# A dequantized linear layer whose weights come in as rows over ACT's queue and are added on PE

## The chip, the cores and the metric

The kernel runs on one core of one Trainium2 chip. The metric is the device time of one execution in microseconds, as the median of several runs. Engines are named as in the profile: PE does the matmuls, DVE and ACT elementwise work, POOL small setup work; SP only issues DMAs. The profile's granted clock is TensorE's, as a share of its full speed.

## The reference

`x` is 32 x 64 tokens of 1024 numbers. The layer's weight is a float matrix plus a weighted sum of 32 integer matrices; the bias is built in the same way.

```python
def _L0_cond_ref(x, weight, bias, scale, wq, wscale, wzp, bq, bscale, bzp):
    dW = jnp.einsum('i,ijk->jk', scale * wscale, wq.astype(f32)) + jnp.dot(scale, wzp.astype(f32))
    W = weight + dW
    db = jnp.einsum('i,ij->j', scale * bscale, bq.astype(f32)) + jnp.dot(scale, bzp.astype(f32))
    b = bias + db
    return jnp.einsum('bsi,oi->bso', x, W) + b
x = x + _L0_cond_ref(x, ...)
```

`wq` is 32 x 1024 x 1024 int32, 128 MiB; `x` and the output have 8 MiB each, `weight` 4 MiB.

## The kernel before

The 1024 output rows of the weight are worked off in 16 units (`UNITS`) of 64 rows (`H`). For one unit the 32 integer matrices are taken in eight steps (`NF`) of four matrices (`F`): a tile of 1 MiB holds, on 128 partitions, 32 row pairs for each of four matrices, and lies in one of five slots of `ring`. The float rows of the unit come into `stage`, on every fourth partition, all else in it being zero; POOL adds ones to the diagonal there (the residual x), twice 32 elements a partition, for even and odd rows.

DVE (L244) does one step per tile: `W = ring * coef_f + W`; in the first step of a unit `stage` stands in the place of `W`. `W` has two places, so that DVE can begin the next unit. At tile 4 of the first unit DVE also builds the rows of the bias (`bias_rows`, L225).

PE's `add_w` (L289) waits for all eight sums of a unit (`summed`) and adds the four groups of partitions with a matrix of zeros and ones (`fold`): four matmuls into `turn`, each for 32 partitions of the result. A float32 matmul is two instructions in the profile. ACT takes that to `folded` and adds the zero-point sum (`take_folded`, L422), PE turns it (`turn_w`, L298), ACT takes it to `WT` (`take_w`, L428), and PE multiplies x with it (L350: 32 matmuls a unit). ACT adds the bias, PE turns the products back, ACT takes them to `y`. In the last unit this is done in halves, with two matmuls ahead of it that only keep PE busy (`keep_warm`, L314), then `add_last` (L323).

Queues: SP issues x in four DMAs, then the 128 tiles of `wq` in order. A tile waits until DVE is done with the slot. Between tiles 5 and 6 of each unit SP issues the `stage` load of the next unit (L169); that of the first unit is issued by ACT (L402), behind three broadcasts of coefficients and ahead of the small loads for the bias, `bq_rows` (32 rows of 4 KB, on partitions 0 to 31 of `W`) among them. When the tiles are issued, SP stores the finished seven eighths of the output, and the rest in four pieces at the end. All engines wait on semaphores written out by hand in the order of the code.

Of the kernel before, what the change touches and what calls it, by code (L numbers as in the profile page):

```python
# [13 lines left out]
F = 4  # L14
G = P // F
BANK = 512
# [4 lines left out]
def cond_linear_residual(nc: bass.Bass, x, scale, wq, wscale, bq, bscale, zp, weight, bias, out):  # L21
# [7 lines left out]
    SLOT = 2 * IN  # L29
# [3 lines left out]
    assert Q == 4 and N % F == 0 and TT % X_TILE == 0 and NF > RING and H == 2 * G  # L33
# [8 lines left out]
    with ctx:  # L42
# [16 lines left out]
        fold = sb("fold", [P, G])  # L59
# [20 lines left out]
        stage_loaded = sem("stage_loaded")  # L80
# [3 lines left out]
        stage_zeroed = sem("stage_zeroed")  # L84
# [26 lines left out]

        b_rows = W[0:N + 1, 1, 0:OUT]
        bq_rows = W[0:N, 1, OUT:2 * OUT].bitcast(I32)

# [30 lines left out]
        def last_w_turned(s):  # L145
            return turn[:, 2 + (UNITS - 1 + s) % 2, 0:BANK // 2].rearrange("k (j r c) -> k j r c", r=2, c=G)

        def last_WT(s):
            return WT[:, (UNITS - 1) % 2, s * KT // 2:(s + 1) * KT // 2, :].rearrange("k j (c r) -> k j r c", r=2)

        def paired_rows(rows):
            return rows.rearrange("(c r) k -> c (r k)", r=2)

        @block.sync
        def _(sp):
            for i in range(TT // X_TILE):
                sp.dma_start(y[:, i * X_TILE:(i + 1) * X_TILE, :], x_rows[:, i * X_TILE:(i + 1) * X_TILE, :]  # L157
                             ).then_inc(x_loaded[i], 16)
            for t in range(UNITS * NF):
                u, i = t // NF, t % NF  # L160
                if t >= RING:
                    sp.wait_ge(summed, t - RING + 1)
                sp.dma_start(ring[:, t % RING, :],  # L163
                             wq[i:N:NF, u * H:(u + 1) * H, :].rearrange("a (c r) k -> c a (r k)", r=2)
                             ).then_inc(tile_loaded[t % RING], 16)
                if i == RING and u + 1 < UNITS:

                    sp.wait_ge(summed, u * NF + 1)
                    sp.dma_start(stage[0:P:F, :], paired_rows(weight[(u + 1) * H:(u + 2) * H, :])  # L169
                                 ).then_inc(stage_loaded, 16)  # L170


            sp.wait_ge(banks_free, (UNITS - 2) * PAIRS)
            sp.dma_start(out_rows[:, :, 0:(NB - 1) * P], y[:, :, 0:(NB - 1) * P]).then_inc(stored, 16)
            for q in range(Q):
                sp.wait_ge(banks_free, (UNITS - 1) * PAIRS + q + 1)
                sp.dma_start(out_rows[:, q * QT:(q + 1) * QT, (NB - 1) * P:],
                             y[:, q * QT:(q + 1) * QT, (NB - 1) * P:]).then_inc(stored, 16)
            sp.wait_ge(stored, 16 * (1 + Q))

        @block.gpsimd
        def _(pool):
            nc.gpsimd.memset(stage[:, :], 0.0).then_inc(stage_zeroed, 1)
            nc.gpsimd.memset(ident[:, :], 0.0).then_inc(zeroed, 1)
            nc.gpsimd.memset(pick[:, :, :], 0.0).then_inc(zeroed, 1)
            pool.wait_ge(zeroed, 2)
# [6 lines left out]
            pool.wait_ge(picked, F)  # L193
            for u in range(UNITS):
                pool.wait_ge(stage_loaded, 16 * (u + 1))
                for r in range(2):
                    at = r * IN + u * H + r
                    diag = stage[:, at:at + H - 1:2]
                    nc.gpsimd.tensor_tensor(diag, diag, pick[:, 0, :], ALU.add).then_inc(resid_added, 1)  # L199

        @block.vector
        def _(dve):
            dve.wait_ge(picked, F)
            nc.vector.reduce_sum(fold[:, :], pick[:, :, :].rearrange("p a c -> p c a"), axis=AX.X).then_inc(setup, 1)
# [4 lines left out]
            dve.wait_ge(setup, 4)  # L209
# [10 lines left out]
            def bias_rows():  # L220
                dve.wait_ge(bias_loaded, 5 * 16)
                nc.vector.memset(b_coef[N:N + 1, :], 1.0).then_inc(b_rows_ready, 1)  # L222
                nc.vector.tensor_copy(zp_colf[:, :], zp_col[:, :]).then_inc(setup, 1)  # L223
                dve.wait_ge(setup, 6)
                nc.vector.tensor_scalar(b_rows[0:N, :], bq_rows[:, :], bscale_col[:, 0:1], zp_colf[:, 0:1],  # L225
                                        ALU.mult, ALU.add).then_inc(b_rows_ready, 1)

            for t in range(UNITS * NF):
                u, i = t // NF, t % NF
                part = W[:, u % 2, :]  # L230
                if i == 0:
                    dve.wait_ge(resid_added, 2 * (u + 1))
                    if u == 1:

                        dve.wait_ge(b_done, 1)
                    if u >= 2:

                        dve.wait_ge(w_added, u - 1)
                if t == RING - 1:
                    bias_rows()  # L240
                dve.wait_ge(tile_loaded[t % RING], 16 * (t // RING + 1))  # L241
                if i:
                    dve.wait_ge(summed, t)  # L243
                nc.vector.scalar_tensor_tensor(  # L244
                    out=part, in0=ring[:, t % RING, :], scalar=coef_f[:, i:i + 1],
                    in1=part if i else stage[:, :], op0=ALU.mult, op1=ALU.add).then_inc(summed, 1)

            dve.wait_ge(w_added, UNITS + 1)
            dve.wait_ge(setup, 6)
# [9 lines left out]
        def _(pe):  # L259
# [19 lines left out]
            pe.wait_ge(setup, 1)  # L279

            def add_w(u):


                pe.wait_ge(summed, (u + 1) * NF)
                if u >= 2:
                    pe.wait_ge(w_folded, u - 1)
                for j in range(4):
                    rows = W[:, u % 2, j % 2 * IN:(j % 2 + 1) * IN].rearrange("p (m h k) -> p h m k", h=2, k=P)
                    mm = nc.tensor.matmul(turn[j * G:(j + 1) * G, u % 2, :], fold[:, :], rows[:, j // 2, :, :],  # L289
                                          start=True, stop=True)  # L290
                mm.then_inc(w_added, 1)
# [17 lines left out]
            def keep_warm():  # L309

                pe.wait_ge(summed, UNITS * NF - 1)
# [4 lines left out]
            def add_last():  # L316
                u = UNITS - 1
                pe.wait_ge(summed, UNITS * NF)
                for s in range(2):
                    pe.wait_ge(w_folded, u - s)  # L320
                    for j in range(4):
                        rows = W[:, u % 2, j % 2 * IN:(j % 2 + 1) * IN].rearrange("p (m h k) -> p h m k", h=2, k=P)
                        mm = nc.tensor.matmul(last_added(s)[j * G:(j + 1) * G, :], fold[:, :],  # L323
                                              rows[:, j // 2, 2 * s:2 * s + 2, :], start=True, stop=True)
                    mm.then_inc(w_added, 1)
# [15 lines left out]
            for u in range(UNITS - 1):  # L341

                pe.wait_ge(WT_ready, u + 1)
                for b in range(PAIRS):
                    if u >= 2:
                        pe.wait_ge(banks_free, (u - 2) * PAIRS + b + 1)
                    for k in range(KT):
                        for h in range(2):
                            at = (2 * b + h) * BANK
                            mm = nc.tensor.matmul(acc[h * H:(h + 1) * H, bank(u, b), :], WT[:, u % 2, k, :],  # L350
                                                  xT[:, k, at:at + BANK], start=(k == 0), stop=(k == KT - 1))
                    mm.then_inc(bank_done, 1)
                if u + 2 == UNITS:
                    keep_warm()
# [19 lines left out]
            for q in range(Q):  # L374

                pe.wait_ge(banks_free, (UNITS - 3 if q < PAIRS else UNITS - 2) * PAIRS + q % PAIRS + 1)
                for k in range(KT):
                    if q == 0 and k == KT // 2:
                        pe.wait_ge(half_ready, 1)
                    for h in range(2):  # L380
                        at = q * BANK + h * (BANK // 2)
                        mm = nc.tensor.matmul(acc[h * H:(h + 1) * H, last_bank(q), 0:BANK // 2],  # L382
                                              WT[:, (UNITS - 1) % 2, k, :], xT[:, k, at:at + BANK // 2],
# [7 lines left out]
        def _(act):  # L391
# [9 lines left out]
            act.wait_ge(stage_zeroed, 1)  # L401
            act.dma_start(stage[0:P:F, :], paired_rows(weight[0:H, :])).then_inc(stage_loaded, 16)  # L402
# [13 lines left out]
            act.wait_ge(setup, 5)  # L416
# [73 lines left out]
```

## Time and profile before

| | |
|---|---|
| time, median of 3 runs | 383.11 us (383.08 to 383.27) |
| profiled execution, its own time | 382.98 us |
| its span, first to last instruction | 380.8 us |
| moved by DMA | 155.63 MB, 98.6% of 16 engines' span in SP's queue |
| granted clock of TensorE, mean | 0.928 |

The span is what the profile's views divide up; the 2.2 us between it and the execution's time lie outside of them. Shares of busy time are means over the span; the chain that ended last goes back from the last instruction to what released each piece of work.

### The profile page before, as it was taken

How to read it: one execution, taken by the hardware profiler on the slowest of the kernel's cores; microseconds unless marked ns; L12 is line 12 of the kernel's file. 1: busy time of each engine (PE TensorE's matmuls, PEld its weight loads, DVE VectorE, ACT ScalarE, POOL GpSimd, SP SyncE). 2: the span in 40 equal slices, each digit the busy share in tenths (PEclk: the TensorE clock that was granted, in tenths of full speed). 3: DMA queues.
4: the chain of work that ended last, by engine and by line, in shares of the span. 5: the costliest groups of instructions: out<-in, count | busy, mean ns of one | idle time of the engine just before them, and what ended most of it. 6: DMA issues, size and time to landing. Idle time of an engine off the chain costs nothing.

```text
span 380.8 us, 3916 instructions
## 1 busy us (share of the span) xinstructions
PE 306.2 (80%) x1612; PEld 126.1 (33%) x1612; DVE 306.4 (80%) x146; ACT 74.8 (20%) x114; POOL 33.1 (9%) x44
## 2 busy tenths in 40 slices
PE   0981349997979798897979797969789696969996
PEld 0870313333324242333333232314232232323363
DVE  0018998998999898989899998989898989989701
ACT  1682010301212121203030211202121203021210
POOL 3000002010020202020202001020202020100000
PEclk9997557998989989898989899999999999999999
DMA  7999999999999999999999999999999999999994
GB/s 253 432 383 422 423 420 422 422 420 420 422 420 421 422 421 422 422 419 424 419 420 421 421 422 421 421 422 419 422 419 422 423 419 422 421 422 422 417 409 134
DMA packets 24595, 155.63 MB, mean 409 GB/s; under 512 B 3041, under 2 KB 5089, under 8 KB 7170
## 3 DMA queue, kind: packets, MB, share of 16 engines
q1 hardware_dynamic: 23904, 154.94, 98.6%
q10 hardware_dynamic: 674, 0.45, 0.4%
q8 instruction: 13, 0.21, 0.2%
q14 instruction: 4, 0.03, 0.0%
HBM read 146.99 MB, written 8.39 MB: 408 GB/s over the span
## 4 chain that ended last, share of the span: by engine, by line
DMA 69%; DVE 23%; PE 5%; issue 1%; SPq 1%; DVEq 0%; ACT 0%; ACTq 0%
DMA ring<-_itok_Bx4096x_dram 69%; DVE W L244 23%; PE acc L382 4%; SPq L163 1%; SPq L157 1%; PE acc L369 0%; PE turn L323 0%; PE acc L305 0%; ACT yT L461 0%; PE turn L334 0%; DVE y L256 0%; DVEq L241 0%; DVEq L243 0%; DVE zp_colf L223 0%; DVE b_coef L222 0%
## 5 line engine op out<-in xcount | busy, mean ns | idle before, releaser
L244 DVE SCALAR_TENSOR_TENSOR W<-ring,coef_f,W 128x2048 f32<-128x2048 int32 x112 | 263.4, 2352 | 23.8 <-DMA ring<-_itok_Bx4096x_dram 13.3
L350 PE MATMUL acc<-xT,WT 128*64 128x512 f32 x960 | 212.0, 600 | 4.6 <-ACT WT L428 4.6
L350 PEld LDWEIGHTS acc<-xT,WT 128*64 128x64 f32 x960 | 68.8, 138 | 138.4 <-issue 131.2
L433 ACT ACTIVATE yT<-acc,b_col 128x512 f32<-128x512 f32 x30 | 20.6, 687 | 189.8 <-PE acc L350 189.8
L199 POOL TENSOR_TENSOR stage<-stage,pick 128x32 f32<-128x32 f32 x32 | 29.9, 954 | 299.8 <-DMA stage<-in_L_cond_weight_dram 299.8
L289 PE MATMUL turn<-W,fold 128*32 128x512 f32 x120 | 23.4, 862 | 40.5 <-DVE W L244 40.5
L244 DVE SCALAR_TENSOR_TENSOR W<-ring,coef_f,stage 128x2048 f32<-128x2048 int32 x16 | 37.6, 2352 | 11.6 <-DMA ring<-_itok_Bx4096x_dram 11.6
L267 PE MATMUL turn<-ident,y 128*128 128x128 f32 x128 | 17.9, 295 | 11.6 <-DMA y<-in_x_dram 10.8
L305 PE MATMUL acc<-ident,yT 128*128 128x128 f32 x120 | 22.7, 321 | 0.0
L305 PEld LDWEIGHTS acc<-ident,yT 128*128 128x128 f32 x120 | 16.3, 165 | 18.5 <-issue 17.6
L422 ACT ACTIVATE folded<-turn,zp_sum 128x512 f32<-128x512 f32 x15 | 10.3, 687 | 54.2 <-PE turn L289 54.2
L289 PEld LDWEIGHTS turn<-W,fold 128*32 128x32 f32 x120 | 2.6, 119 | 52.8 <-DVE W L244 45.7
L267 PEld LDWEIGHTS turn<-ident,y 128*128 128x128 f32 x128 | 15.4, 152 | 13.9 <-issue 9.8
L411 ACT COPY xT<-turn 128x1024 f32<-128x1024 f32 x16 | 15.8, 1013 | 6.8 <-PE turn L267 6.5
L438 ACT COPY y<-acc 128x512 f32<-128x512 f32 x30 | 16.2, 600 | 0.0
L382 PE MATMUL acc<-xT,WT 128*64 128x256 f32 x128 | 14.5, 381 | 0.0
L298 PE MATMUL turn<-ident,folded 128*128 128x128 f32 x60 | 12.6, 348 | 2.2 <-ACT folded L422 2.2
L256 DVE COPY y<-acc 128x256 f32<-128x256 f32 x4 | 1.7, 425 | 14.8 <-PE acc L369 14.8
L275 PE MATMUL acc<-b_coef,W 33*64 33x1 f32 x64 | 3.6, 243 | 11.4 <-DVE W L225 11.4
L207 DVE TENSOR_TENSOR coef<-scale_all,wscale_all 128x32 f32<-128x32 f32 x1 | 0.2, 195 | 15.4 <-DMA zp_all<-in__lenS_dram 15.4
L428 ACT COPY WT<-turn 128x512 f32<-128x512 f32 x15 | 9.4, 627 | 14.3 <-PE turn L298 14.3
L298 PEld LDWEIGHTS turn<-ident,folded 128*128 128x128 f32 x60 | 8.7, 182 | 6.6 <-ACT folded L422 6.0
(35 smaller groups left out, 31.8 us busy)
## 6 DMA issues: line engine op xcount, KB each, us to landing
ring<-_itok_Bx4096x_dram SPq DMA_DIRECT2D x128, 1024.0 KB, 10.6
y<-in_x_dram SPq DMA_DIRECT2D x4, 2048.0 KB, 15.8
out_dram<-y SPq DMA_DIRECT2D x1, 7168.0 KB, 25.4
stage<-in_L_cond_weight_dram SPq DMA_DIRECT2D x15, 256.0 KB, 10.0
out_dram<-y SPq DMA_DIRECT2D x4, 256.0 KB, 3.1
stage<-in_L_cond_weight_dram ACTq DMA_DIRECT2D x1, 256.0 KB, 19.6
W<-in_itok_Bx_dram ACTq DMA_DIRECT2D x1, 128.0 KB
scale_all<-in_condB_scale_dram ACTq DMA_DIRECT2D x1, 16.0 KB, 9.1
```

Source lines behind the costliest of these rows:

```text
L199: nc.gpsimd.tensor_tensor(diag, diag, pick[:, 0, :], ALU.add).then_inc(resid_added, 1)
L244: nc.vector.scalar_tensor_tensor(out=part, in0=ring[:, t % RING, :], scalar=coef_f[:, i:i + 1], in1=part if i else stage[:, :], op0=ALU.mu ...
L267: mm = nc.tensor.transpose(x_turn(t)[:, k * P:(k + 1) * P], y[:, t, k * P:(k + 1) * P], ident[:, :])
L289: mm = nc.tensor.matmul(turn[j * G:(j + 1) * G, u % 2, :], fold[:, :], rows[:, j // 2, :, :], start=True, stop=True)
L298: mm = nc.tensor.transpose(turn[:, 2 + u % 2, m * P:(m + 1) * P], folded[:, m * P:(m + 1) * P], ident[:, :])
L305: mm = nc.tensor.transpose(acc[:, bank(u, b), t * P:(t + 1) * P], yT[:, b, t * P:(t + 1) * P], ident[:, :])
L350: mm = nc.tensor.matmul(acc[h * H:(h + 1) * H, bank(u, b), :], WT[:, u % 2, k, :], xT[:, k, at:at + BANK], start=(k == 0), stop=(k == KT - 1))
L382: mm = nc.tensor.matmul(acc[h * H:(h + 1) * H, last_bank(q), 0:BANK // 2], WT[:, (UNITS - 1) % 2, k, :], xT[:, k, at:at + BANK // 2], star ...
L411: nc.scalar.copy(xT[:, :, t * P:(t + 1) * P], x_turn(t).rearrange("k (j p) -> k j p", p=P)).then_inc(xT_ready, 1)
L422: nc.scalar.activation(folded[:, :], turn[:, u % 2, :], ACT.Identity, bias=zp_sum[:, 0:1]).then_inc(w_folded, 1)
L433: nc.scalar.activation(yT[:, b, :], acc[:, bank(u, b), :], ACT.Identity, bias=b_col[:, u:u + 1]).then_inc(yT_ready, 1)
L438: nc.scalar.copy(y_bank(u, b), as_bank(u, b)).then_inc(banks_free, 1)
```

## The change

- The float rows of a unit are loaded as they lie: 64 rows of 4 KB into a new buffer `wgt`, on partitions 0 to 63. ACT issues each load, the next unit's right behind its instruction that writes `folded`. `stage` and its memset are gone.
- POOL adds the diagonal with one instruction of 64 x 64.
- DVE's first step of a unit is a multiplication, `W = ring * coef_f`; it waits for no load of weights.
- PE adds the weights: `begin_add` starts each of the four sums of a unit with a matmul of `selected` (which picks even or odd rows) and `wgt`, ahead of the wait for `summed`; `add_groups` goes on with what `add_w` did.
- `keep_warm` moves into `add_last`, behind the `begin_add` of the last unit.
- `WT` has one place for two. `b_rows` moves from `W` to `yT`, and DVE no longer waits for `b_done`.
- The sizes are written in terms of `R`, the rows in a partition; with R = 2 they are as before (F = 4, G = C = 32, S = 1), and the last tile is still loaded and added in one piece.

```diff
+R = 2
+F = P * R // H
 G = P // F
+C = 32
+S = C // G
...
-        stage = sb("stage", [P, SLOT])
+        wgt = sb("wgt", [H, IN])
-        WT = sb("WT", [P, 2, KT, H])
+        WT = sb("WT", [P, KT, H])
...
-        b_rows = W[0:N + 1, 1, 0:OUT]
-        bq_rows = W[0:N, 1, OUT:2 * OUT].bitcast(I32)
+        b_rows = yT[0:N + 1, :, :].rearrange("p s f -> p (s f)")
+        bq_rows = b_rows[0:N, :].bitcast(I32)
...
-                if i == RING and u + 1 < UNITS:
-
-                    sp.wait_ge(summed, u * NF + 1)
-                    sp.dma_start(stage[0:P:F, :], paired_rows(weight[(u + 1) * H:(u + 2) * H, :])
-                                 ).then_inc(stage_loaded, 16)
...
             for u in range(UNITS):
-                pool.wait_ge(stage_loaded, 16 * (u + 1))
-                for r in range(2):
-                    at = r * IN + u * H + r
-                    diag = stage[:, at:at + H - 1:2]
-                    nc.gpsimd.tensor_tensor(diag, diag, pick[:, 0, :], ALU.add).then_inc(resid_added, 1)
+                pool.wait_ge(wgt_loaded, 16 * (u + 1))
+                diag = wgt[:, u * H:(u + 1) * H]
+                nc.gpsimd.tensor_tensor(diag, diag, ident[0:H, 0:H], ALU.add).then_inc(resid_added, 1)
...
+                    if i == 0:
+                        nc.vector.tensor_scalar(part, ints, coef_f[:, i:i + 1], None, ALU.mult).then_inc(summed, 1)
+                    else:
+                        dve.wait_ge(summed, t)
+                        nc.vector.scalar_tensor_tensor(out=part, in0=ints, scalar=coef_f[:, i:i + 1], in1=part,
+                                                       op0=ALU.mult, op1=ALU.add).then_inc(summed, 1)
...
+            def begin_add(u, to, m0, m1):
+
+                for j in range(4):
+                    nc.tensor.matmul(to[j * C:(j + 1) * C, :], selected[:, j % 2, :],
+                                     every_other(wgt[:, :], j // 2)[:, m0:m1, :], start=True, stop=False)
...
             def add_w(u):
-                pe.wait_ge(summed, (u + 1) * NF)
+                pe.wait_ge(resid_added, u + 1)
                 if u >= 2:
                     pe.wait_ge(w_folded, u - 1)
+                begin_add(u, turn[:, u % 2, :], 0, KT // 2)
+                pe.wait_ge(summed, (u + 1) * NF)
+                add_groups(u, turn[:, u % 2, :], 0, KT // 2)
...
+            def add_last():
+                u = UNITS - 1
+                pe.wait_ge(resid_added, UNITS)
+                pe.wait_ge(w_folded, u)
+                for h in range(2):
+                    begin_add(u, last_added(h), 2 * h, 2 * h + 2)
+
+                pe.wait_ge(summed, UNITS * NF + LAST_STEPS - 2)
                 pe.wait_ge(banks_free, (UNITS - 3) * PAIRS + 1)
                 for k in range(2):
                     nc.tensor.matmul(acc[:, last_bank(0), :], xT[:, k, 0:P], xT[:, k, 0:BANK], start=True, stop=True)
...
-            act.wait_ge(stage_zeroed, 1)
-            act.dma_start(stage[0:P:F, :], paired_rows(weight[0:H, :])).then_inc(stage_loaded, 16)
+            act.dma_start(wgt[:, :], unit_rows(0)).then_inc(wgt_loaded, 16)
...
                 nc.scalar.activation(folded[:, :], turn[:, u % 2, :], ACT.Identity,
                                      bias=zp_sum[:, 0:1]).then_inc(w_folded, 1)
 
+                act.dma_start(wgt[:, :], unit_rows(u + 1)).then_inc(wgt_loaded, 16)
```

## Rows read from the trace of the kernel before

**Rows 1.** The page: busy time of each engine, and GB/s in 40 equal slices.
```profile
PE 306.2 (80%) x1612; PEld 126.1 (33%) x1612; DVE 306.4 (80%) x146; ACT 74.8 (20%) x114; POOL 33.1 (9%) x44
...
GB/s 253 432 383 422 423 420 422 422 420 420 422 420 421 422 421 422 422 419 424 419 420 421 421 422 421 421 422 419 422 419 422 423 419 422 421 422 422 417 409 134
```
**Rows 2.** The page: the chain that ended last, shares of the span by engine.
```profile
DMA 69%; DVE 23%; PE 5%; issue 1%; SPq 1%; DVEq 0%; ACT 0%; ACTq 0%
```
**Rows 3.** The chain in order of time, 109 to 133 us: start, us, what.
```profile
109.44 10.02 DMA ring<-_itok_Bx4096x_dram
...
119.49 2.36 DVE W L244
...
121.86 10.73 DMA ring<-_itok_Bx4096x_dram
```
**Rows 4.** Windows of two units: length, busy time of each engine, PEclk, DMA share, GB/s.
```profile
91.50:132.60 41.10, 36.22 (x172) 13.53 (x176) 37.62 (x16) 7.32 (x12) 4.50 (x4) 0.92 1.01 420
298.10:339.10 41.00, 33.41 (x172) 11.92 (x176) 37.63 (x16) 7.30 (x12) 4.01 (x4) 1.00 1.01 421
```
**Rows 5.** Timeline of PE: three of 15 additions; start, us, and idle time before it.
```profile
72.06 1.06 PE L289 MATMUL turn<-W,fold 128*32 128x512 f32 x8
...
173.58 1.94 PE L289 MATMUL turn<-W,fold 128*32 128x512 f32 x8 [2.13 <-DVE W L244]
...
318.49 1.06 PE L289 MATMUL turn<-W,fold 128*32 128x512 f32 x8 [3.28 <-DVE W L244]
```
**Rows 6.** Timeline, 340 to 360 us: the last two units on ACT and PE.
```profile
340.13 0.69 ACT L422 ACTIVATE folded<-turn,zp_sum 128x512 f32<-128x512 f32 x1 [3.71 <-PE turn L289]
...
341.56 0.63 ACT L428 COPY WT<-turn 128x512 f32<-128x512 f32 x1 [0.75 <-PE turn L298]
...
342.24 13.95 PE L350 MATMUL acc<-xT,WT 128*64 128x512 f32 x64 [0.28 <-ACT WT L428]
...
356.35 1.98 PE L314 MATMUL acc<-xT 128*128 128x512 f32 x4 [0.16 <-DVE W L244]
...
358.81 1.07 PE L323 MATMUL turn<-W,fold 128*32 128x256 f32 x16 [0.47 <-DVE W L244]
```
**Rows 7.** DMA queues, 20.0 to 20.5 us: packets, MB, share of 16 engines (q10 ACT's).
```profile
q10 hardware_dynamic: 10, 0.08, 38.8%
q1 hardware_dynamic: 5, 0.08, 38.2%
```
**Rows 8.** DMA queues, 31 to 36 us (q1 is SP's queue).
```profile
DMA packets 291, 2.12 MB, mean 424 GB/s; under 512 B 32, under 2 KB 32, under 8 KB 32
...
q1 hardware_dynamic: 291, 2.12, 101.8%
```
**Rows 9.** DMA queues, 25.5 to 27.5 us.
```profile
DMA packets 105, 0.58 MB, mean 291 GB/s; under 512 B 18, under 2 KB 18, under 8 KB 50
...
q1 hardware_dynamic: 55, 0.45, 79.2%
q10 hardware_dynamic: 50, 0.13, 22.0%
```
**Rows 10.** DMA queues, 24.0 to 25.5 us.
```profile
q1 hardware_dynamic: 80, 0.57, 90.6%
q10 hardware_dynamic: 80, 0.00, 3.7%
```
**Rows 11.** Groups of instructions: busy us, mean ns of one, idle before them.
```profile
L244 DVE SCALAR_TENSOR_TENSOR W<-ring,coef_f,stage 128x2048 f32<-128x2048 int32 x16 | 37.6, 2352 | 11.6 <-DMA ring<-_itok_Bx4096x_dram 11.6
L199 POOL TENSOR_TENSOR stage<-stage,pick 128x32 f32<-128x32 f32 x32 | 29.9, 954 | 299.8 <-DMA stage<-in_L_cond_weight_dram 299.8
...
L225 DVE TENSOR_SCALAR W<-W,bscale_col,zp_colf 32x1024 f32<-32x1024 int32 x1 | 0.8, 799 | 0.0
```
**Rows 12.** Timeline of the start: ACT's issue of a weight load, DVE's first step.
```profile
2.56 0.53 ACTq L402 DMA_DIRECT2D stage<-in_L_cond_weight_dram  x1
...
28.88 2.35 DVE L244 SCALAR_TENSOR_TENSOR W<-ring,coef_f,stage 128x2048 f32<-128x2048 int32 x1 [7.60 <-DMA ring<-_itok_Bx4096x_dram]
```

More of the change, by code:

```diff
@@ L13 @@
 H = P // 2
-F = 4
+R = 2
+F = P * R // H
 G = P // F
+C = 32
+S = C // G
 BANK = 512
@@ L28, in cond_linear_residual @@
     NB = OUT // P
-    SLOT = 2 * IN
+    SLOT = R * IN
+    W_PLACES = 2
+    LAST_STEPS = R // 2
     NF = N // F
@@ L32, in cond_linear_residual @@
     PAIRS = Q // 2
-    assert Q == 4 and N % F == 0 and TT % X_TILE == 0 and NF > RING and H == 2 * G
+    assert Q == 4 and N % F == 0 and TT % X_TILE == 0 and H == R * G and R % 2 == 0
     x_rows = x.rearrange("b s k -> (b s) k").rearrange("(p t) k -> p t k", t=TT)
@@ L50, in cond_linear_residual @@
         xT = sb("xT", [P, KT, TOK])
-        W = sb("W", [P, 2, SLOT])
-        stage = sb("stage", [P, SLOT])
+        W = sb("W", [P, W_PLACES, SLOT])
+        wgt = sb("wgt", [H, IN])
         folded = sb("folded", [P, BANK])
-        WT = sb("WT", [P, 2, KT, H])
+        WT = sb("WT", [P, KT, H])
         yT = sb("yT", [P, 2, BANK])
@@ L58, in cond_linear_residual @@
         pick = sb("pick", [P, F, G])
-        fold = sb("fold", [P, G])
+        fold = sb("fold", [P, S, C])
+        selected = sb("selected", [H, 2, C])
         group = sb("group", [P, F])
@@ L79, in cond_linear_residual @@
         x_loaded = [sem(f"x_loaded{i}") for i in range(TT // X_TILE)]
-        stage_loaded = sem("stage_loaded")
+        tail_loaded = sem("tail_loaded")
+        wgt_loaded = sem("wgt_loaded")
         coefs_loaded = sem("coefs_loaded")
         bias_loaded = sem("bias_loaded")
-        stage_zeroed = sem("stage_zeroed")
         zeroed = sem("zeroed")
@@ L145, in last_w_turned, with unit_rows, every_other, sums_of @@
         def last_w_turned(s):
-            return turn[:, 2 + (UNITS - 1 + s) % 2, 0:BANK // 2].rearrange("k (j r c) -> k j r c", r=2, c=G)
+            return turn[:, 2 + (UNITS - 1 + s) % 2, 0:BANK // 2].rearrange("k (j r c) -> k j r c", r=R, c=G)
         def last_WT(s):
-            return WT[:, (UNITS - 1) % 2, s * KT // 2:(s + 1) * KT // 2, :].rearrange("k j (c r) -> k j r c", r=2)
-        def paired_rows(rows):
-            return rows.rearrange("(c r) k -> c (r k)", r=2)
+            return WT[:, s * KT // 2:(s + 1) * KT // 2, :].rearrange("k j (c r) -> k j r c", r=R)
+        def unit_rows(u):
+            return weight[u * H:(u + 1) * H, :]
+        def every_other(rows, h):
+            return rows.rearrange("p (m h k) -> p h m k", h=2, k=P)[:, h, :, :]
+        def sums_of(u, r):
+            return W[:, u % W_PLACES, r * IN:(r + 1) * IN]
         @block.sync
@@ L162, in _ @@
                     sp.wait_ge(summed, t - RING + 1)
-                sp.dma_start(ring[:, t % RING, :],
-                             wq[i:N:NF, u * H:(u + 1) * H, :].rearrange("a (c r) k -> c a (r k)", r=2)
-                             ).then_inc(tile_loaded[t % RING], 16)
-                if i == RING and u + 1 < UNITS:
-                    sp.wait_ge(summed, u * NF + 1)
-                    sp.dma_start(stage[0:P:F, :], paired_rows(weight[(u + 1) * H:(u + 2) * H, :])
-                                 ).then_inc(stage_loaded, 16)
+                src = wq[i:N:NF, u * H:(u + 1) * H, :]
+                if t + 1 < UNITS * NF:
+                    sp.dma_start(ring[:, t % RING, :], src.rearrange("a (c r) k -> c a (r k)", r=R)
+                                 ).then_inc(tile_loaded[t % RING], 16)
+                else:
+                    for r in range(0, R, 2):
+                        sp.dma_start(ring[:, t % RING, r * IN:(r + 2) * IN],
+                                     src.rearrange("a (c h r) k -> h c a (r k)", h=R // 2, r=2)[r // 2, :, :, :]
+                                     ).then_inc(tail_loaded if r else tile_loaded[t % RING], 16)
             sp.wait_ge(banks_free, (UNITS - 2) * PAIRS)
@@ L182, in _ @@
         def _(pool):
-            nc.gpsimd.memset(stage[:, :], 0.0).then_inc(stage_zeroed, 1)
             nc.gpsimd.memset(ident[:, :], 0.0).then_inc(zeroed, 1)
             nc.gpsimd.memset(pick[:, :, :], 0.0).then_inc(zeroed, 1)
-            pool.wait_ge(zeroed, 2)
+            nc.gpsimd.memset(fold[:, :, :], 0.0).then_inc(zeroed, 1)
+            pool.wait_ge(zeroed, 3)
             nc.gpsimd.affine_select(out=ident[:, :], in_=ident[:, :], compare_op=ALU.not_equal, fill=1.0,
@@ L192, in _ @@
                                         base=-a, pattern=[[-F, G]], channel_multiplier=1).then_inc(picked, 1)
-            pool.wait_ge(picked, F)
+            pool.wait_ge(ident_ready, 1)
             for u in range(UNITS):
-                pool.wait_ge(stage_loaded, 16 * (u + 1))
-                for r in range(2):
-                    at = r * IN + u * H + r
-                    diag = stage[:, at:at + H - 1:2]
-                    nc.gpsimd.tensor_tensor(diag, diag, pick[:, 0, :], ALU.add).then_inc(resid_added, 1)
+                pool.wait_ge(wgt_loaded, 16 * (u + 1))
+                diag = wgt[:, u * H:(u + 1) * H]
+                nc.gpsimd.tensor_tensor(diag, diag, ident[0:H, 0:H], ALU.add).then_inc(resid_added, 1)
         @block.vector
@@ L203, in _ @@
             dve.wait_ge(picked, F)
-            nc.vector.reduce_sum(fold[:, :], pick[:, :, :].rearrange("p a c -> p c a"), axis=AX.X).then_inc(setup, 1)
+            dve.wait_ge(zeroed, 3)
+            for s in range(S):
+                nc.vector.reduce_sum(fold[:, s, s * G:(s + 1) * G], pick[:, :, :].rearrange("p a c -> p c a"),
+                                     axis=AX.X).then_inc(setup, 1)
+            dve.wait_ge(ident_ready, 1)
+            nc.vector.tensor_copy(selected[:, :, :].rearrange("p e (s c) -> p (e s) c", c=G),
+                                  ident[0:H, 0:H].rearrange("p (c r) -> p r c", r=R)).then_inc(setup, 1)
             nc.vector.reduce_sum(group[:, :], pick[:, :, :], axis=AX.X).then_inc(setup, 1)
@@ L208, in _ @@
             nc.vector.tensor_tensor(zp_terms[:, :], scale_all[:, :], zp_all[:, :], ALU.mult).then_inc(setup, 1)
-            dve.wait_ge(setup, 4)
+            dve.wait_ge(setup, S + 4)
             nc.vector.tensor_scalar(coef_f[:, :], coef[:, 0:NF], group[:, 0:1], None, ALU.mult).then_inc(coef_ready, 1)
@@ L223, in bias_rows @@
                 nc.vector.tensor_copy(zp_colf[:, :], zp_col[:, :]).then_inc(setup, 1)
-                dve.wait_ge(setup, 6)
+                dve.wait_ge(setup, S + 6)
                 nc.vector.tensor_scalar(b_rows[0:N, :], bq_rows[:, :], bscale_col[:, 0:1], zp_colf[:, 0:1],
@@ L229, in _ @@
                 u, i = t // NF, t % NF
[L230 to L238, printed above, removed]
+                if i == 0 and u >= W_PLACES:
+                    dve.wait_ge(w_added, u - W_PLACES + 1)
                 if t == RING - 1:
                     bias_rows()
[L241 to L246, printed above, removed]
+                last = t + 1 == UNITS * NF
+                for r in range(0, R, 2) if last else [0]:
+                    cols = slice(r * IN, (r + 2) * IN) if last else slice(0, SLOT)
+                    part, ints = W[:, u % W_PLACES, cols], ring[:, t % RING, cols]
+                    if r:
+                        dve.wait_ge(tail_loaded, 16)
+                    else:
+                        dve.wait_ge(tile_loaded[t % RING], 16 * (t // RING + 1))
+                    if i == 0:
+                        nc.vector.tensor_scalar(part, ints, coef_f[:, i:i + 1], None, ALU.mult).then_inc(summed, 1)
+                    else:
+                        dve.wait_ge(summed, t)
+                        nc.vector.scalar_tensor_tensor(out=part, in0=ints, scalar=coef_f[:, i:i + 1], in1=part,
+                                                       op0=ALU.mult, op1=ALU.add).then_inc(summed, 1)
             dve.wait_ge(w_added, UNITS + 1)
-            dve.wait_ge(setup, 6)
+            dve.wait_ge(setup, S + 5)
             nc.vector.tensor_scalar(last_folded(1), last_added(1), zp_sum[:, 0:1], None, ALU.add).then_inc(half_folded, 1)
@@ L278, in _, with add_groups @@
             pe.wait_ge(xT_ready, TT)
-            pe.wait_ge(setup, 1)
+            pe.wait_ge(setup, S + 1)
+            def begin_add(u, to, m0, m1):
+                for j in range(4):
+                    nc.tensor.matmul(to[j * C:(j + 1) * C, :], selected[:, j % 2, :],
+                                     every_other(wgt[:, :], j // 2)[:, m0:m1, :], start=True, stop=False)
+            def add_groups(u, to, m0, m1):
+                for s in range(S):
+                    for j in range(4):
+                        mm = nc.tensor.matmul(to[j * C:(j + 1) * C, :], fold[:, s, :],
+                                              every_other(sums_of(u, j % 2 * S + s), j // 2)[:, m0:m1, :],
+                                              start=False, stop=(s == S - 1))
+                mm.then_inc(w_added, 1)
             def add_w(u):
-                pe.wait_ge(summed, (u + 1) * NF)
+                pe.wait_ge(resid_added, u + 1)
                 if u >= 2:
                     pe.wait_ge(w_folded, u - 1)
[L287 to L291, printed above, removed]
+                begin_add(u, turn[:, u % 2, :], 0, KT // 2)
+                pe.wait_ge(summed, (u + 1) * NF)
+                add_groups(u, turn[:, u % 2, :], 0, KT // 2)
             def turn_w(u):
@@ L307, in turn_back @@
                 mm.then_inc(y_turned, 1)
-            def keep_warm():
-                pe.wait_ge(summed, UNITS * NF - 1)
+            def add_last():
[5 more added lines that the diff above has]
+                pe.wait_ge(summed, UNITS * NF + LAST_STEPS - 2)
                 pe.wait_ge(banks_free, (UNITS - 3) * PAIRS + 1)
@@ L314, in keep_warm @@
                     nc.tensor.matmul(acc[:, last_bank(0), :], xT[:, k, 0:P], xT[:, k, 0:BANK], start=True, stop=True)
[L316 to L325, printed above, removed]
+                pe.wait_ge(summed, UNITS * NF + LAST_STEPS - 1)
+                for h in range(2):
+                    add_groups(u, last_added(h), 2 * h, 2 * h + 2)
             def turn_last():
@@ L349, in _ @@
                             at = (2 * b + h) * BANK
-                            mm = nc.tensor.matmul(acc[h * H:(h + 1) * H, bank(u, b), :], WT[:, u % 2, k, :],
+                            mm = nc.tensor.matmul(acc[h * H:(h + 1) * H, bank(u, b), :], WT[:, k, :],
                                                   xT[:, k, at:at + BANK], start=(k == 0), stop=(k == KT - 1))
                     mm.then_inc(bank_done, 1)
-                if u + 2 == UNITS:
-                    keep_warm()
                 if u + 2 < UNITS:
@@ L382, in _ @@
                         mm = nc.tensor.matmul(acc[h * H:(h + 1) * H, last_bank(q), 0:BANK // 2],
-                                              WT[:, (UNITS - 1) % 2, k, :], xT[:, k, at:at + BANK // 2],
+                                              WT[:, k, :], xT[:, k, at:at + BANK // 2],
                                               start=(k == 0), stop=(k == KT - 1))
@@ L415, in _ @@
             act.wait_ge(b_taken, 1)
-            act.wait_ge(setup, 5)
+            act.wait_ge(setup, S + 5)
             def take_folded(u):
@@ L423, in take_folded @@
                                      bias=zp_sum[:, 0:1]).then_inc(w_folded, 1)
+                act.dma_start(wgt[:, :], unit_rows(u + 1)).then_inc(wgt_loaded, 16)
             def take_w(u):
                 act.wait_ge(w_turned, u + 1)
-                nc.scalar.copy(WT[:, u % 2, :, :].rearrange("k j (c r) -> k j r c", r=2),
-                               turn[:, 2 + u % 2, :].rearrange("k (j r c) -> k j r c", r=2, c=G)).then_inc(WT_ready, 1)
+                nc.scalar.copy(WT[:, :, :].rearrange("k j (c r) -> k j r c", r=R),
+                               turn[:, 2 + u % 2, :].rearrange("k (j r c) -> k j r c", r=R, c=G)).then_inc(WT_ready, 1)
             def take_product(u, b):
```

## The prediction

> **What bounds the kernel now.** I read the page's busy shares first: PE and DVE are both busy for 80% of the span, and in the 40 slices the DMA engines move 417 to 424 GB/s from the fourth to the 38th [rows 1]. So three resources are candidates, and the chain that ended last decides: 69% of it is the DMA that fills `ring`, 23% the DVE step that reads it [rows 2]. In order of time the chain is one picture again and again: a tile lands 10.02 us after its slot was freed, DVE takes 2.36 us, the next tile of that slot starts [rows 3]. Five slots go round in 10.02 + 2.36 + 0.05 = 12.43 us, 2.49 us a tile. Is that the rate of the engines or the round trip of a slot? Where the 256 KB of a `stage` load stand in the queue too, the landing takes 10.73 us [rows 3]: it grows by 0.7 us, about what 256 KB cost at 421 GB/s (0.62 us). A landing that grows with the bytes ahead of it is time in a queue. The windows of two units say the same: 41.0 us, DMA share 1.01, 421 GB/s, while DVE is busy for 37.6 us of them [rows 4]. So the 16 DMA engines set the pace, DVE is 8% behind, and PE waits 2.1 to 3.3 us per unit for the sums [rows 5]. At the end come DVE's last step, the addition on PE and the last products [rows 6].
>
> The sum is made against the profiled execution: 382.98 us, of which 380.8 us are span; the median of the runs is 383.11 us. Two versions can be told apart from about 0.2%, 0.77 us.
>
> **The load of the weights.** Bytes and count don't change: 16 loads of 256 KB, all ahead of the last tile. What changes is the queue, the row (64 packets of 4 KB for 32 of 8 KB) and the place: partitions 0 to 63 side by side, where `stage` took every fourth of 128. Since the DMA engines set the pace, their price counts in full, from the first load on.
>
> The trace has both kinds of load on ACT's queue. The first `stage` load ran beside x: 10 packets of 8 KB in half a microsecond took 38.8% of 16 engines, 0.31 us each, and the five 16 KB packets of SP's queue 0.61 us each [rows 7]. That is the ordinary price: 259 packets of 8 KB (291 less 32 small ones) in 101.8% of 16 x 5 us are 0.314 us each [rows 8]. So ACT's queue as such costs nothing. The other kind is `bq_rows`: 32 rows of 4 KB on 32 adjacent partitions, between 25.5 and 27.5 us. There SP's 55 packets of 8 KB took 79.2% of 32 us, 0.46 us each, ACT's 32 of 4 KB (with 18 small ones) 0.22 us each, where half of 0.314 is 0.157, and the rate fell to 291 GB/s [rows 9]. The tiny loads just ahead are not the cause: 80 small packets on ACT's queue between 24 and 25.5 us took 3.7%, and SP's 0.57 MB took 90.6% of 24 us, 38 us per MB, as in the ordinary stretch (81.4 us for 2.12 MB) [rows 8, 10]. So 4 KB rows on adjacent low partitions stretched themselves and the ring's packets beside them.
>
> The new load is this kind, twice as long: 64 rows over 16 engines are four packets each. Lower bound: no stretch, as in rows 7, 0. Upper bound: the 2 us lost (424 - 291) x 2 us = 266 KB, 0.63 us, for 32 packets; twice that is 1.25 us a load [rows 8, 9]. Between: a pair of one ring packet and one row took (0.46 - 0.31) + (0.22 - 0.16) = 0.21 us too long, four pairs 0.84 us. I take 0.84: the nearest row is `bq_rows`, and the edges of a load, which the 2 us include, aren't doubled in a longer one. 16 x 0.84 = 13.4 us; the ends are 0 and 20 us.
>
> The Trainium skill has a rule that speaks against this place too: "SBUF — State Buffer", Door 1: The DMA port swizzle, says that what counts is how many of 16 ports the partitions reach, that 0 to 63 reach only eight, as 0 to 31 do, and that 1 MiB went at 196 GB/s there and at 328 GB/s over all 128. By it, a load that alone takes twice its 0.62 us adds some 10 us in all and the kernel would take 393 us (an estimate from that page of the Trainium skill). The trace agrees with the rule in kind, the stretch at `bq_rows`, and makes it dearer [rows 9].
>
> **DVE.** The first step of a unit becomes a multiplication of 128x2048. The nearest row is the TENSOR_SCALAR of `bias_rows`, 0.80 us for 1024 elements; the step now takes 2.352 us [rows 11]. So it lies between 0.80 and 2.35 us, and I take 1.6, twice the row: 0.75 us a unit. It is worth nothing while the tile it waits for isn't there: DVE stood idle ahead of these steps for 11.6 us in all, on the ring's DMA [rows 11]. The wait for `resid_added` that goes ended behind that DMA as well. The work that hides it is the ring's stream; if that were faster, DVE would be next, 37.6 us of 41.0.
>
> **PE.** `begin_add` puts four matmuls (eight instructions) ahead of the wait for the sums. The like eight took 1.06 us in one unit and 1.94 us in another [rows 5]. PE idles there for 2.1 to 3.3 us, in one unit (72.06 us) not at all; there it comes late by 1 to 2 us, and the next user of that place in `W` is a unit away. So nothing, and with the cover gone 1.1 us a unit. In the last unit eight shorter matmuls go in ahead of the two warming ones. Now PE ends its products at 342.24 + 13.95 = 356.19 us, the warming runs from 356.35 for 1.98 us, and the addition starts at 358.81, just behind DVE [rows 6]. With 1.07 us more (the 16 instructions of L323) the warming would end at 359.4, 0.5 us late. But the last weight load now falls into the last unit (ACT issues it after `folded`), so the sums come 0.62 us and more later against PE: nothing, at worst 0.5 us.
>
> `begin_add` also waits for POOL, and POOL for the load. ACT issues it at 340.1 us or, at worst, behind `folded` at 340.8; PE asks at 356.2 [rows 6]. 15 us hold a landing of 10.73 us and POOL's addition (0.95 us mean, one instead of two) [rows 3, 11]. Later than that, and PE waits, then the sums.
>
> **ACT, SP, POOL, start.** ACT's issue takes 0.53 us [rows 12]; behind it stands the copy to `WT`, which waits 0.75 us for PE anyway [rows 6]. SP loses 15 issues. `WT` with one place costs no wait: PE turns the next weights only behind the products that read the old ones. At the start POOL's memset of `stage` goes and the first load issues earlier, but DVE's first step waits for the ring until 28.88 us [rows 12]; `b_rows` in `yT` is the same load.
>
> Sum: 382.98 + 13.4 = 396.4 us.
>
> **Rivals.** *Clean half rate:* the load takes twice its 0.62 us and delays nothing beyond. For it: the direction of rows 9. Against: there ring packets grew too. 16 x 0.62 = 9.9, 392.9 us. (It is what the Trainium skill's rule above, of "SBUF — State Buffer", Door 1, would make of the load.) *Full scaling:* 1.25 us a load, 403.0 us; for it the measured loss, against it the edges. *No change:* 64 adjacent partitions, unlike 32, don't stretch, or something else caused the dip at 26 us; for it rows 7. 383.0 us. *Faster:* the slot's round trip is the bound, not the engines. Then the shorter DVE step counts: at most 1.55 us in one of eight steps, 8 tiles per unit, five slots: 1.55 / 5 = 0.31 us a unit, 5 us, 378.0 us. It decides if the landing stays at 10.0 us when DVE frees a slot earlier; rows 3 and the share of 1.01 speak against. *PE late in the last unit:* 0.5 us, up to 2 if the granted clock is down there, 383.5 to 385 us.
>
> **Chances.** Forecast 0.32, its own range 388 to 400 (0.3 to 1.06 us a load); half rate 0.23; full scaling 0.14; no change 0.17; faster 0.08; PE late 0.06, half of it too small to be told. So faster 0.08, same 0.20, slower 0.72. The range takes in no change and most of the way to full scaling: 382.5 to 402.
>
> **What would show it.** In the changed kernel's DMA view: ACT's queue with 15 more loads of 256 KB, and in the stretches behind each `folded` a rate below 420 GB/s, ring packets over 0.314 us, a landing above 11 us; windows of two units of 42.7 us with the DMA share still near 1. DVE's first step below 2.35 us and its idle time up. PE's adding no later behind DVE than now. Wrong if two units still take 41.0 us (the load doesn't stretch) or less (slot round trip), or if the time is lost at PE or behind the last tile.

## The result, and the profile after

The changed kernel takes 399.66 us (median of six runs, 398.99 to 400.33), the kernel before 383.19 us beside it: 1.0429 times as long, 95% interval 1.0416 to 1.0443. 16.5 us were lost; 13.4 were forecast, and 399.66 lies near the upper end of the range of 382.5 to 402. That range took in no change as well, so the forecast is held here by what it said would be seen: the dips, the late tiles and the longer units. The profiled execution took 399.55 us, its span 397.8.

The page of the changed kernel: GB/s in 40 slices, and the two queues (q1 SP's, q10 ACT's).

```profile
GB/s 265 425 339 420 422 396 402 415 378 422 369 420 378 422 377 421 376 419 389 411 414 384 421 373 422 377 419 382 422 377 419 409 395 420 385 420 376 418 413 141
...
q1 hardware_dynamic: 23184, 151.00, 95.2%
q10 hardware_dynamic: 1906, 4.38, 3.9%
```

Where [rows 1] stayed between 417 and 424 GB/s, about every second slice now dips, down to 369; a unit is about two slices long. The bytes are the same (155.65 MB, 155.63 before). Windows of two units of the changed kernel (length, PE, PEld, DVE, ACT, POOL, PEclk, DMA share, GB/s):

```profile
91.00:134.00 43.00, 38.16 (x188) 13.97 (x186) 35.27 (x17) 7.31 (x12) 0.63 (x2) 0.92 1.01 399
289.60:332.80 43.20, 37.93 (x188) 13.69 (x189) 35.49 (x16) 7.31 (x12) 4.82 (x2) 0.92 1.01 401
```

Against 41.0 to 41.1 us in [rows 4] two units are about 2.1 us longer, at the same DMA share of 1.01: the DMA engines aren't idle, their packets take longer. DVE has less to do than before (35.3 for 37.6 us). In which microseconds it happens is seen in one unit: ACT's issue and POOL's addition in the timeline, then windows of 1 us.

```profile
333.91 0.47 ACTq L453 DMA_DIRECT2D wgt<-in_L_cond_weight_dram  x1
...
341.28 0.31 POOL L212 TENSOR_TENSOR wgt<-wgt,ident 64x64 f32<-64x64 f32 x1 [18.33 <-DMA wgt<-in_L_cond_weight_dram]
```

```profile
337.00:338.00 1.00, 1.00 (x8) 0.36 (x6) 0.87 (x2) 0.00 (x0) 0.00 (x0) 1.00 1.06 422
338.00:339.00 1.00, 1.00 (x6) 0.29 (x4) 1.00 (x1) 0.00 (x0) 0.00 (x0) 1.00 1.02 279
339.00:340.00 1.00, 1.00 (x8) 0.36 (x6) 1.00 (x1) 0.00 (x0) 0.00 (x0) 1.00 1.02 274
340.00:341.00 1.00, 1.00 (x8) 0.36 (x6) 0.18 (x1) 0.00 (x0) 0.00 (x0) 1.00 1.00 328
341.00:342.00 1.00, 1.00 (x6) 0.29 (x4) 0.13 (x1) 0.00 (x0) 0.31 (x1) 1.00 1.00 418
```

Three windows at 279, 274 and 328 GB/s, and on both sides of them the usual rate. The queues in these three microseconds:

```profile
DMA packets 160, 0.88 MB, mean 294 GB/s; under 512 B 28, under 2 KB 28, under 8 KB 77
...
q1 hardware_dynamic: 95, 0.68, 76.5%
q10 hardware_dynamic: 65, 0.20, 24.7%
```

It is the picture of [rows 9]: 0.68 MB are 83 ring packets (12 of the 95 are small ones), and 76.5% of 48 us, three microseconds of 16 engines, over 83 are 0.44 us each, for 0.31 in [rows 8]; 49 rows of 4 KB (with 16 small packets) took 24.7% of 48 us, 0.24 us each. The chain in order of time shows the ring's tiles late: 11.74 us where the load is in the way, for 10.73 us in [rows 3], and 10.03 us, as there, where it isn't.

```profile
308.66 11.74 DMA ring<-_itok_Bx4096x_dram
...
322.80 10.03 DMA ring<-_itok_Bx4096x_dram
```

DVE's two kinds of step, to be held against [rows 11] (busy us, mean ns, idle before them), behind them the other seven steps of a unit in the kernel before, and PE ahead of the last addition, against [rows 6]:

```profile
L267 DVE SCALAR_TENSOR_TENSOR W<-ring,coef_f,W 128x2048 f32<-128x2048 int32 x112 | 263.5, 2353 | 56.7 <-DMA ring<-_itok_Bx4096x_dram 48.2
...
L264 DVE TENSOR_SCALAR W<-ring,coef_f 128x2048 f32<-128x2048 int32 x16 | 20.6, 1287 | 12.7 <-DMA ring<-_itok_Bx4096x_dram 12.4
```

```profile
L244 DVE SCALAR_TENSOR_TENSOR W<-ring,coef_f,W 128x2048 f32<-128x2048 int32 x112 | 263.4, 2352 | 23.8 <-DMA ring<-_itok_Bx4096x_dram 13.3
```

```profile
372.18 1.07 PE L307 MATMUL turn<-wgt,selected 64*32 64x256 f32 x16
373.27 1.98 PE L353 MATMUL acc<-xT 128*128 128x512 f32 x4
375.73 1.07 PE L314 MATMUL turn<-W,fold 128*32 128x256 f32 x16 [0.47 <-DVE W L267]
```

The multiplication saves 1.07 us a step, 17.0 us in 16 steps, and none of it shortens the time: DVE's idle time ahead of its steps went from 35.4 us (23.8 and the 11.6 of [rows 11]) to 69.4, by those 17 us and by the 17.0 by which the span grew. PE still waits 0.47 us for DVE at the end.

### The profile page after: what moved, and what is told of

Read it like the earlier page. It is cut to its first block, busy times and chain, and to the rows that moved or that the text cites. A ratio compares the mean times of both kernels' runs of the same rounds, so it can differ in the third digit from the quotient of the medians.

```text
span 397.8 us, 4173 instructions
## 1 busy us (share of the span) xinstructions
PE 329.9 (83%) x1748; PEld 135.1 (34%) x1748; DVE 289.5 (73%) x147; ACT 74.9 (19%) x114; POOL 16.6 (4%) x28
## 2 busy tenths in 40 slices
DMA packets 25108, 155.65 MB, mean 391 GB/s; under 512 B 3041, under 2 KB 5089, under 8 KB 8194
## 4 chain that ended last, share of the span: by engine, by line
DMA 73%; DVE 20%; PE 5%; SPq 1%; issue 1%; ACT 0%; DVEq 0%; ACTq 0%
DMA ring<-_itok_Bx4096x_dram 73%; DVE W L267 19%; PE acc L411 4%; SPq L179 0%; SPq L171 0%; DVE W L264 0%; PE acc L398 0%; PE turn L314 0%; PE acc L339 0%; ACT yT L491 0%; PE turn L365 0%; DVE y L278 0%; DVEq L266 0%; DVE zp_colf L243 0%; DVE b_coef L242 0%
## 5 line engine op out<-in xcount | busy, mean ns | idle before, releaser
L381 PE MATMUL acc<-xT,WT 128*64 128x512 f32 x960 | 214.4, 605 | 2.3 <-ACT WT L458 2.2
L314 PE MATMUL turn<-W,fold 128*32 128x512 f32 (+1 forms) x136 | 22.9, 757 | 37.2 <-DVE W L267 37.2
L264 DVE TENSOR_SCALAR W<-ring,coef_f 128x2048 f32<-128x2048 int32 x16 | 20.6, 1287 | 12.7 <-DMA ring<-_itok_Bx4096x_dram 12.4
L212 POOL TENSOR_TENSOR wgt<-wgt,ident 64x64 f32<-64x64 f32 x16 | 15.1, 941 | 345.8 <-DMA wgt<-in_L_cond_weight_dram 345.8
L339 PE MATMUL acc<-ident,yT 128*128 128x128 f32 x120 | 26.8, 365 | 0.0
L339 PEld LDWEIGHTS acc<-ident,yT 128*128 128x128 f32 x120 | 19.5, 190 | 16.9 <-issue 16.9
L289 PEld LDWEIGHTS turn<-ident,y 128*128 128x128 f32 x128 | 17.4, 165 | 14.3 <-issue 10.5
L307 PE MATMUL turn<-wgt,selected 64*32 64x512 f32 (+1 forms) x136 | 17.9, 602 | 0.0
L332 PE MATMUL turn<-ident,folded 128*128 128x128 f32 x60 | 14.2, 382 | 2.0 <-ACT folded L450 2.0
L297 PE MATMUL acc<-b_coef,yT 33*64 33x1 f32 x64 | 3.6, 243 | 10.0 <-DVE yT L245 10.0
## 6 DMA issues: line engine op xcount, KB each, us to landing
ring<-_itok_Bx4096x_dram SPq DMA_DIRECT2D x128, 1024.0 KB, 11.6
```

What stands on the lines that cost most here:

```text
L212: nc.gpsimd.tensor_tensor(diag, diag, ident[0:H, 0:H], ALU.add).then_inc(resid_added, 1)
L264: nc.vector.tensor_scalar(part, ints, coef_f[:, i:i + 1], None, ALU.mult).then_inc(summed, 1)
L289: mm = nc.tensor.transpose(x_turn(t)[:, k * P:(k + 1) * P], y[:, t, k * P:(k + 1) * P], ident[:, :])
L307: nc.tensor.matmul(to[j * C:(j + 1) * C, :], selected[:, j % 2, :], every_other(wgt[:, :], j // 2)[:, m0:m1, :], start=True, stop=False)
L314: mm = nc.tensor.matmul(to[j * C:(j + 1) * C, :], fold[:, s, :], every_other(sums_of(u, j % 2 * S + s), j // 2)[:, m0:m1, :], start=False, ...
L339: mm = nc.tensor.transpose(acc[:, bank(u, b), t * P:(t + 1) * P], yT[:, b, t * P:(t + 1) * P], ident[:, :])
```

## The experiments

All times stand beside runs of the kernel before on the same chip; the ratio is to it.

**Place or queue?** `spread64` moves the rows of `wgt`, nothing else (`selected` and the diagonal are read from the same columns of `ident`, and `begin_add` contracts over 128 partitions, the unused ones zero).

```diff
-        wgt = sb("wgt", [H, IN])
+        wgt = sb("wgt", [P, IN])
...
+        wgt_rows = wgt[0:P:2, :]
+        at_row = ident[:, 0:P:2]
...
-                act.dma_start(wgt[:, :], unit_rows(u + 1)).then_inc(wgt_loaded, 16)
+                act.dma_start(wgt_rows, unit_rows(u + 1)).then_inc(wgt_loaded, 16)
```

> The changed kernel, with its 64 weight rows on every second partition (0, 2, ..., 126) instead of 0 to 63; ACT's queue, rows of 4 KB, begin_add and the multiplication stay. Theory 'place' (the loss is the rows' place, partitions 0 to 63, which collide with the ring's packets): 382.5 to 384 us, no stretch of 1 us where the load lands, rate near 420 GB/s throughout. Rival 'queue' (two queues at a time, or rows of 4 KB, cost the time): 399 us as in the changed kernel. Rival 'PE' (begin_add or the wait for it costs the time): 399 us too.

383.18 us, ratio 1.0005 (0.9996 to 1.0014). The whole loss is gone with the place. The window of two units has its old length and rate again:

```profile
297.70:338.80 41.10, 36.71 (x184) 12.76 (x184) 35.55 (x17) 7.29 (x12) 2.51 (x2) 0.96 1.01 421
```

Two units' loads stand in that window, 4 KB rows on ACT's queue. So neither that queue, nor the rows' size, nor `begin_add`, nor POOL's addition costs the time by itself.

**Which place?** `mid64` puts the rows on 64 adjacent partitions, only 32 further up.

```diff
+        wgt_rows = wgt[H // 2:H // 2 + H, :]
+        at_row = ident[:, H // 2:H // 2 + H]
```

> As spread64, but the 64 rows on the adjacent partitions 32 to 95. Theory 'halves' (a load is slow where it stays within the partitions 0 to 63; one that straddles both halves is not): 382.5 to 385 us. Rival 'neighbours' (adjacent partitions as such collide): 397 to 400 us. Rival 'queue': 399 us.

383.21 us, 1.0007 (0.9997 to 1.0017). Adjacency as such costs nothing: partitions 32 to 95 are free (383.21 us), 0 to 63 cost 16.5 us. No run put the rows on 64 to 127. The Trainium skill's "SBUF — State Buffer", Door 1: The DMA port swizzle, states that the partitions 0 to 63 reach only eight of 16 ports and 64 to 127 the other eight; by it 32 to 95 reach all 16. The two runs agree with it.

**The place alone, on SP's queue.** `low64_sp` is the changed kernel with the loads back on SP, `before_low32` the kernel before with its `stage` rows packed together (the float weights then go to the wrong groups).

```diff
+                if i == RING and u:
+                    sp.wait_ge(w_added, u)
+                    sp.dma_start(wgt[:, :], unit_rows(u)).then_inc(wgt_loaded, 16)
...
-                act.dma_start(wgt[:, :], unit_rows(u + 1)).then_inc(wgt_loaded, 16)
```

> The changed kernel, with the loads of units 1 to 15 issued by SP, between ring tiles 5 and 6 of their own unit, on partitions 0 to 63 as before. Theory 'place': still slow, 392 to 401 us, since the rows go to the same partitions. Rival 'queue' (two queues side by side are what costs): 383 to 384 us.

```diff
-                    sp.dma_start(stage[0:P:F, :], paired_rows(weight[(u + 1) * H:(u + 2) * H, :])
+                    sp.dma_start(stage[0:G, :], paired_rows(weight[(u + 1) * H:(u + 2) * H, :])
```

> The kernel before, with one thing changed: the 32 row pairs of 8 KB of each stage load lie on partitions 0 to 31 instead of every fourth one, so the float weights and the residual are added to the wrong groups and rows. Same queue (SP), same packets, same instructions. Theory 'place': 391 to 400 us, 0.5 to 1.06 us a load more. Rivals 'queue' and 'PE': 383 us.

414.44 us (1.0813, 1.0761 to 1.0865) and 417.10 us (1.0883, 1.0844 to 1.0922). The place alone makes the kernel before slow, with none of the change's other parts in it. But both lie well above what was expected: on SP's queue a load costs about 2.0 us beyond its bytes (31.3 us over spread64, one load of 16 still on ACT's queue), twice as much as on ACT's. SP's new wait for `w_added` isn't what costs: the DMA share is 1.01 in low64_sp too (91 to 135 us), and before_low32, which has no such wait, loses as much. The dip is longer and deeper; windows of `low64_sp`:

```profile
215.00:216.00 1.00, 1.00 (x6) 0.29 (x4) 0.91 (x1) 0.00 (x0) 0.00 (x0) 1.00 0.99 410
216.00:217.00 1.00, 1.00 (x8) 0.40 (x6) 0.88 (x1) 0.00 (x0) 0.00 (x0) 1.00 1.08 283
217.00:218.00 1.00, 1.00 (x8) 0.32 (x6) 1.00 (x1) 0.47 (x1) 0.00 (x0) 1.00 1.05 274
218.00:219.00 1.00, 1.00 (x6) 0.29 (x4) 0.47 (x1) 0.22 (x1) 0.00 (x0) 1.00 1.03 258
219.00:220.00 1.00, 1.00 (x8) 0.40 (x6) 0.00 (x0) 0.00 (x0) 0.00 (x0) 1.00 0.99 229
220.00:221.00 1.00, 1.00 (x8) 0.32 (x6) 0.87 (x1) 0.00 (x0) 0.00 (x0) 1.00 0.96 332
```

In the changed kernel 62 of the load's 64 rows passed in 2.5 us (337.5 to 340 us); here 59 of them took 4 us (216 to 220 us), with slow ring packets beside them all the while. Why they take longer on the ring's own queue stays open.

**The queue alone.** `before_act_queue` leaves place and rows of the kernel before and lets ACT issue.

```diff
-                    sp.dma_start(stage[0:P:F, :], paired_rows(weight[(u + 1) * H:(u + 2) * H, :])
-                                 ).then_inc(stage_loaded, 16)
...
+            def load_next(u):
+                act.wait_ge(summed, u * NF + 1)
+                act.dma_start(stage[0:P:F, :], paired_rows(weight[(u + 1) * H:(u + 2) * H, :])
+                              ).then_inc(stage_loaded, 16)
```

> The kernel before, with the stage loads of units 1 to 15 issued by ACT instead of SP; place, rows of 8 KB and the addition by DVE stay. Theory 'place': 383 us, within 0.5. Rival 'queue': several us more, up to 399 us.

383.07 us, 1.0001 (0.9992 to 1.001). With the rows on every fourth partition the queue makes no difference. On 0 to 63, ACT's and SP's queue were 15 us apart (399.66 and 414.44 us), though the two kernels also issue the load at different times. The Trainium skill's "DMA: Bandwidth & Descriptors", Issuing engines are not separate DMA queues, says that DMAs run on the same 16 DMA engines and interleave, whichever engine started them. before_act_queue agrees with it.

**The row it was forecast from.** Three kernels add a load of 128 KB per unit to `spread64`, which nobody reads, on ACT's queue: 32 rows on every fourth partition, 32 rows on partitions 0 to 31 as `bq_rows` has them, 16 rows of 8 KB on 0 to 15. The lines shown are of the second, `extra_low32`.

```diff
+                act.wait_ge(spare_loaded, 16 * (u + 1))
+                act.dma_start(spare[0:H // 2, :], weight[0:H // 2, :]).then_inc(spare_loaded, 16)
```

> spread64 with a further load of 128 KB per unit on ACT's queue, read by nobody: 32 rows of 4 KB on every fourth partition of 128. Theory 'place': only its bytes count, 131072 B at 421 GB/s are 0.31 us, 16 loads 5.0 us: 388 us. Rival 'two loads in ACT's queue collide': above 392 us.

388.23 us (1.0136, 1.0121 to 1.0151): its bytes and no more (5.05 us over spread64, for 5.0 expected).

> The same further load with its 32 rows on partitions 0 to 31, as bq_rows lie. Theory 'place': 388 us and the loss seen beside bq_rows before, 0.63 us a load, 10 us: 398 us. Rival 'it takes the pair of all 64 partitions, or 256 KB': 388 us.

397.51 us (1.0378, 1.0361 to 1.0396). (397.51 - 388.23) / 16 = 0.58 us a load; the dip of [rows 9] had been read as 0.63.

> The same 128 KB with 16 rows of 8 KB on partitions 0 to 15. Theory 'place' (the fewer distinct places of the 16 engines' writes, the dearer): dearer than extra_low32, about three times its loss if four engines instead of two write in one place: 405 to 425 us. Rival 'what counts is the row of 4 KB, or the half 0 to 63 as a whole': as extra_low32, 398 us, or 388 us.

405.79 us (1.0593, 1.0577 to 1.0609), 1.10 us a load: the same bytes, twice the loss when packed twice as tightly, not three times. So "the lower half as a whole" isn't the only measure, and rows of 4 KB aren't needed for a loss. The rows here are also twice as long, but that doesn't explain the doubling by itself: on SP's queue 32 rows of 8 KB on partitions 0 to 31 (before_low32, 34.1 us lost) cost little more than 64 rows of 4 KB on 0 to 63 (low64_sp, 31.3 us).

**What else could have been hidden.** `spread64_no_begin` takes the matmuls of `begin_add` out of spread64 (the float weights are then loaded and not added), `spread64_ring6` sets `RING = 6` in it.

> spread64 without the matmuls of begin_add, so the float weights and the residual are loaded but not added. Theory (PE's extra matmuls lie in its wait for the sums): 383.0 to 383.3 us, as spread64. Rival (they cost time that another part of the change gives back): 0.8 us or more below spread64, down to 366 us if each unit's 1.06 us counted.

383.28 us, 1.0003 (0.9994 to 1.0011): PE's extra matmuls cost nothing that can be measured.

> spread64 with six slots in ring for five. Theory 'the 16 DMA engines set the pace': 383 us, landing of a ring tile about 2.5 us longer (12.5 us). Rival 'a slot's round trip sets the pace': below 380 us with the landing still at 10 us.

383.55 us, 1.001 (1.0002 to 1.0019): no gain. The page of spread64_ring6 says what the sixth slot does (KB each, median us to landing):

```profile
ring<-_itok_Bx4096x_dram SPq DMA_DIRECT2D x128, 1024.0 KB, 13.1
```

spread64 has 10.7 us there. One tile more in the queue is one tile's 2.4 us longer in landing: the 16 DMA engines set the pace, not a slot's round trip.

**A version that was to beat both.**

```diff
-R = 2
+R = 4
...
-RING = 5
+RING = 3
...
-    W_PLACES = 2
+    W_PLACES = 1
```

> spread64 with R = 4: tiles of 2 MiB for eight matrices, rows of 16 KB in a partition, three slots, one place in W, the last tile in two halves. If longer packets run at the 432 GB/s that x shows (the ring at 421), 134 MB of ring take 8 us less: 375 us, half a tile more at the end included. Rival: with one place in W DVE waits for PE's addition each unit and three slots don't cover that: 383 us or slower.

678.56 us, 1.7694 (1.7626 to 1.7761). The rival had the direction and not the reason: DVE isn't held by PE, since nearly all of its 377 us of idle time ahead of its steps end with the ring's DMA; the ring itself runs at half its rate. DMA queues of r4_spread, 200 to 240 us:

```profile
DMA packets 661, 8.72 MB, mean 218 GB/s; under 512 B 80, under 2 KB 80, under 8 KB 145
...
q1 hardware_dynamic: 579, 8.44, 97.1%
```

8.44 MB are 515 packets of 16 KB, 1.2 us each, where x's took 0.61 [rows 7]. A tile here is 16 groups of eight partitions instead of 32 of four, and its pieces lie 16 MiB apart in `wq` instead of 32. Whether the writes collide as those of the weights do, or the reads, stays open. None of the versions beat the kernel before.

## Why the prediction held, and where it missed

- *What sets the pace:* the DMA engines. Borne out by spread64_ring6 and by the windows, in which DMA share stays 1.01 while the unit grows.
- *The loss:* rows of 4 KB on low adjacent partitions stretch themselves and the ring's packets. Borne out by spread64, before_act_queue and before_low32, which part place from queue. "Adjacent" was the wrong word: 32 to 95 are adjacent too and free (mid64). Nor does it take rows of 4 KB: before_low32 has rows of 8 KB.
- *Its size was the step that missed:* 0.84 us a load by four pairs, measured 1.03 (399.66 against 383.18 in 16 loads). The stretch of a pair came out as taken: by the packets of the dip a ring packet and a row are (0.44 - 0.31) + (0.24 - 0.16) = 0.21 us too long, though the row's part is larger and the ring packet's smaller. The count did not. The step gave each row one ring packet, but in the dip 83 ring packets went slowly beside 49 rows, 1.7 to one, and [rows 9] had shown the same with 55 beside 32. (83 x 0.13 + 49 x 0.08) / 16 = 0.92 us for these three microseconds, and the rate says the same: (421 - 294) x 3 us are 381 KB, 0.91 us. The load's other 15 rows lie outside of them. The full scaling (1.25 us) was too dear: the like load of extra_low32 lost 0.58 us, not 0.63, and a load of twice its length lost 1.03 us, less than twice that.
- *Half rate, 0.62 us a load:* too cheap by 40% on ACT's queue (1.03 us) and by more than two thirds on SP's (2.0 us).
- *Nothing for DVE:* right; its step came to 1.29 us where 1.6 was taken, and it made no difference.
- *Nothing for PE:* right in the changed kernel, where the last addition still waits for DVE. In the profile of spread64, whose loads don't stretch, the cover is thinner: DVE ends at 359.62 us and PE's addition begins at 360.01, behind the warming matmuls: 0.39 us, within the 0.5 us named for the lost cover. The chain there, from the end of the products on:

```profile
357.10 1.00 PE turn L312 x16
358.10 1.91 PE acc L358 x4
360.01 1.00 PE turn L319 x16
```

- *No change*, *faster* and *PE late in the last unit* (at most 385 us) fell with the result.

## What to carry to other kernels

Where the DMA engines set the pace, a load's price is not its bytes alone: look at where its rows land. 256 KB on partitions 0 to 63 cost 1.03 us (on ACT's queue) to 2.0 us (on SP's) more than the same rows on ACT's queue on every second partition or on 32 to 95, and moving them takes a few lines. A small load of the same kind that is already in the trace tells this ahead: hold the duration of the packets beside it against the usual, and count every slow packet in the stretch, the stream's as well as the load's.

## What was not expected of the hardware

- The same 256 KB on partitions 0 to 63 cost 16.5 us in 16 loads on ACT's queue and 31.3 us with 15 of them on SP's, the queue that also carries the ring; why is open.
- The loss grows with packing: 128 KB lost 0.58 us on 32 low partitions (rows of 4 KB) and 1.10 us on 16 (rows of 8 KB), nothing on every fourth of 128.
- Ring tiles of 16 KB rows in 16 groups of eight partitions ran at 218 GB/s, those of 8 KB rows in 32 groups of four at 421; the cause is open.
